# A vision-transformer layer: output weights taken out of the values, softmax on half of the heads of two tiles, p times v ahead of the next scores

**Profiler page.** One profiled execution on the slowest core, in us unless ns is written; L12 is line 12 of the kernel. 1 busy time (PEld: TensorE's weight loads), 2 busy tenths in 40 slices (PEclk: granted clock), 3 DMA queues, 4 the chain that ended last, 5 costly groups with the idle time before them and its releaser, 6 DMA issues.

```text
span 1058.5 us, 29152 instructions
## 1 busy us (share of the span) xinstructions
PE 1026.3 (97%) x10511; PEld 941.5 (89%) x10511; DVE 823.6 (78%) x2325; ACT 778.0 (73%) x1624; POOL 229.3 (22%) x255
## 2 busy tenths in 40 slices
PE   8899999999999999999999999996699999999998
PEld 4799999999989999999999999985699999999997
DVE  0677877787777778877877888877588888888887
ACT  1577777777777787777777777776488888888885
POOL 2132222333222233332222333224000000000000
PEclk9999999999999999999999999999699999999999
DMA  9870725435260707070625340000011111111111
GB/s 185 162 116 21 106 43 82 67 62 86 42 107 16 116 12 116 12 116 21 105 42 82 59 68 12 12 6 17 16 35 43 47 46 46 46 41 37 43 46 48
DMA packets 114642, 63.09 MB, mean 60 GB/s; under 512 B 90939, under 2 KB 114264, under 8 KB 114520
## 3 DMA queue, kind: packets, MB, share of 16 engines
q1 hardware_dynamic: 114232, 60.98, 31.8%
q10 hardware_dynamic: 288, 0.46, 0.2%
HBM read 48.58 MB, written 12.85 MB: 58 GB/s over the span
## 4 chain that ended last, share of the span: by engine, by line
PE 92%; DVE 4%; ACT 1%; issue 1%; POOL 1%; DMA 0%; DVEq 0%; ACTq 0%
PE bank L779 12%; PE bank L721 10%; PE bank L723 10%; PE bank L722 10%; PE bank L863 8%; PE bank L766 5%; PE bank L827 5%; PE s_ps L840 5%; PE bank L848 4%; PE bank L968 4%; PE bank L828 4%; PE bank L829 4%; PE s_ps L723 2%; PE s_ps L721 2%; PE s_ps L722 2%; PE bank L734 2%
## 5 line engine op out<-in xcount | busy, mean ns | idle before, releaser
L572 ACT ACTIVATE vw<-bank 64x512 f32<-64x512 f32 x294 | 173.6, 591 | 135.3 <-PE bank L829 130.5
L672 ACT ACTIVATE g<-bank,b_col 128x392 f32<-128x392 f32 x256 | 150.8, 589 | 54.1 <-PE bank L723 45.0
L478 POOL TENSOR_TENSOR sm<-sm,smax 128x512 f32<-128x512 f32 x98 | 100.3, 1045 | 400.5 <-DVE smax L1086 400.5
L1273 DVE TENSOR_TENSOR g_lo<-g,g_hi 128x392 fp32r<-128x392 f32 x192 | 108.6, 565 | 54.8 <-ACT g_hi L680 52.2
L779 PE MATMUL bank<-twT,xT 128*128 128x128 f32 x1176 | 147.8, 275 | 1.2 <-ACT xT L563 1.2
L779 PEld LDWEIGHTS bank<-twT,xT 128*128 128x128 f32 x1176 | 138.9, 192 | 2.2 <-ACT xT L563 1.5
L582 ACT ACTIVATE qk<-bank 128x512 f32<-128x512 f32 x196 | 117.2, 598 | 26.5 <-PE bank L723 4.7
L485 POOL TENSOR_TENSOR pe_<-pe_,sinv 128x512 f32<-128x512 f32 x98 | 102.3, 1044 | 119.6 <-DVE sinv L1100 119.6
L721 PE MATMUL bank<-zT_hi,qk_hi 128*128 128x256 f32 x392 | 114.8, 293 | 0.0
L723 PE MATMUL bank<-zT_lo,qk_hi 128*128 128x256 f32 x392 | 110.7, 282 | 0.0
L722 PE MATMUL bank<-zT_hi,qk_lo 128*128 128x256 f32 x392 | 110.6, 282 | 0.0
(11 more groups left out here) (152 smaller groups left out, 2311.3 us busy)
## 6 DMA issues: line engine op xcount, KB each, us to landing
xbuf<-in_x SPq DMA_DIRECT2D x84, 448.0 KB, 10.2
h_dram<-h SPq DMA_DIRECT2D x98, 64.0 KB, 2.1
h_in<-h_dram SPq DMA_DIRECT2D x64, 98.0 KB
out<-o_sb SPq DMA_DIRECT2D x64, 98.0 KB
w_raw<-in_L_ffn_W SPq DMA_DIRECT2D x2, 511.5 KB
w_raw<-in_L_ffn_W SPq DMA_DIRECT2D x2, 448.0 KB
tw_raw<-in_L_tok_w ACTq DMA_DIRECT2D x1, 384.0 KB, 3.4
wq_raw<-in_L_attn_Wq SPq DMA_DIRECT2D x1, 256.0 KB, 8.9
```

The source lines that it names most:

```text
L572: act.activation(vw[q * IMAGES:(q + 1) * IMAGES, e, a, :, :], vw_ps[e][q][a * IMAGES:(a + 1) * IMAGES, :].rearrange("p (t f) -> p t f", f= ...
L672: act.activation(g[:, ring(j, s, halves, 4), :], bank[ring(j, s, halves, 3)][:, 0:PT], ACT.Gelu, bias=b1_col[:, t:t + 1]).then_inc(gelu_do ...
L1273: dve.tensor_tensor(g_lo[:, b, :], g[:, b, :], g_hi[:, b, :].bitcast(F32), ALU.subtract).then_inc(g_ready, 1)
```

**Starting point.**

- median of 3 runs: 1060.48 us (1058.97 to 1061.4)
- profiled execution: 1060.21 us, span 1058.5 us
- TensorE busy (matmul): 1026.3 us, 97%
- VectorE busy: 823.6 us, 78%
- ScalarE busy: 778.0 us, 73%
- GpSimd busy: 229.3 us, 22%
- chain that ended last: TensorE 92%, VectorE 4%
- granted TensorE clock: 0.988

**Computes.**

```python
# x [64,3,224,224]; 16x16 patches -> 196 places, D = 128
h = einsum('bsk,ek->bse', patches, w) + b
# attention with S = the 64 images and B = the 196 places; 8 heads of 64, causal over the images
z = layernorm(h)
q, k, v = z @ Wq.T, z @ Wk.T, z @ Wv.T
scores = where(causal, -1e6, einsum('qbhd,kbhd->qkbh', q, k) / 8)
prob = softmax(scores, axis=1)
h = h + einsum('qkbh,kbhd->qbhd', prob, v).reshape(S, B, 512) @ Wo.T
# then a routed MLP of 6 experts (128 -> 341 -> 128, exact gelu), weighted per image
h = h + sum_e weight[image, e] * (gelu(layernorm(h) @ W1[e] + b1[e]) @ W2[e] + b2[e])
```

**Change tried.** The output weights stay a matrix of their own: the values are z times Wv, 64 columns to a head, one group of three products for each place pair's half a (both tiles' images on the partitions). Queries, keys and scores are laid out so that a softmax pass treats four heads of both tiles, not eight heads of one. p times v is computed transposed, in quarters of 64x64, into `o_ps`; ScalarE evicts it as `oT`, and `attend` multiplies by the output weights. `mix` of duo n-1 stands ahead of the scores of n, `attend` behind the turned z; the embedding's two projections stand together, the last group of keys behind the second transpose of p. VectorE's copies of the values go, and its statistics and the second norm move behind the sums of the softmax.

```diff
-        vw = sb("vw", [P, 2, 2, PAIRS, D], at=one)
+        v = sb("v", [P, 2, HEADS, DH], at=one)
+        oT = sb("oT", [P, 2, PAIRS, P], at=one)
...
-        vo_hi = sb("vo_hi", [P, 2, PAIRS, D], F32R, at=one)
-        vo_lo = sb("vo_lo", [P, 2, PAIRS, D], F32R, at=one)
+        wv_hi = sb("wv_hi", [P, PAIRS, D], F32R, at=one)
+        wv_lo = sb("wv_lo", [P, PAIRS, D], F32R, at=one)
...
-        xT_ps = bank[0:2]
+        xT_ps = [bank[0:2], bank[2:4]]
         kq_ps = bank[0:4]
-        vw_ps = [bank[2:4], bank[0:2]]
+        v_ps, o_ps = bank[0:2], [bank[2], bank[6]]
...
ScalarE
-            def take_vw(n, e, q):
...
-                for a in range(2 if e == 1 else 1):
-                    act.activation(vw[q * IMAGES:(q + 1) * IMAGES, e, a, :, :],
-                                   vw_ps[e][q][a * IMAGES:(a + 1) * IMAGES, :].rearrange("p (t f) -> p t f", f=D),
-                                   ACT.Copy).then_inc(vw_done, 1)
+            def take_v(n, a):
+
+                act.wait_ge(v_ready, n.count(2, a + 1))
+                if a == 0:
+                    until(act, pv_ready, n.count(1, 0))
+                act.activation(v[:, a, :, :], v_ps[a][:, :].rearrange("p (h f) -> p h f", f=DH),
+                               ACT.Copy).then_inc(v_done, 1)
+
+            def take_o(m, e):
+
+                act.wait_ge(pv_ready, m.count(1, 1))
+                until(act, att_ready, m.count(2, e - 1))
+                act.activation(oT[:, e, :, :], o_ps[e][:, :].rearrange("p (t q) -> p t q", q=P),
+                               ACT.Copy).then_inc(oT_done, 1)
...
+                if prev.real():
+                    take_o(prev, 0)
+                    take_o(prev, 1)
                 if n.real():
-                    take_vw(n, 1, 0)
+                    take_v(n, 0)
+                    take_v(n, 1)
                     exponent(n, 0)
-                    take_vw(n, 1, 1)
...
TensorE
-            for i in range(18):
+            for i in range(16):
                 pe.matmul(bank[3][:, :], ident[:, :], mask[:, :, :].rearrange("p h k -> p (h k)"), start=True, stop=True)
...
+            def values(n, a):
...
+                o = v_ps[a][:, :]
+                hi, lo = (zT[:, a, :, :].rearrange("p e k -> p (e k)") for zT in (zT_hi, zT_lo))
+                w_hi, w_lo = (w[:, :, :].rearrange("p t f -> p (t f)") for w in (wv_hi, wv_lo))
+                pe.matmul(o, hi, w_hi, start=True, stop=False)
+                pe.matmul(o, hi, w_lo, start=False, stop=False)
+                pe.matmul(o, lo, w_hi, start=False, stop=True).then_inc(v_ready, 1)
...
-                                k = (e * PAIRS + t) * IMAGES
-                                mm = pe.matmul(s_ps[s, r, k:k + IMAGES], qk[rows, 0, t, e, s], qk[rows, 1, t, e, s],
+                                k = (t * 2 + e) * IMAGES
+                                mm = pe.matmul(s_ps[s, r, k:k + IMAGES], qk[rows, 0, t, a, e, :], qk[rows, 1, t, a, e, :],
                                                start=True, stop=True)
...
+            def mix(m):
+
+                pe.wait_ge(pT_done, m.count(2, 2))
+                pe.wait_ge(v_done, m.count(2, 2))
+                until(pe, oT_done, m.count(2, 0))
+                if m.plus(1).real():
+                    pe.wait_ge(kq_done, m.count(4, 7))
+                for t in range(PAIRS):
+                    for a in range(2):
+                        for e in range(2):
+                            for r in range(2):
+                                keys, s = slice(e * IMAGES, (e + 1) * IMAGES), slice(a * IMAGES, (a + 1) * IMAGES)
+                                mm = pe.matmul(o_ps[e][r * DH:(r + 1) * DH, t * P + a * IMAGES:t * P + (a + 1) * IMAGES],
+                                               v[keys, a, 2 * t + r, :], pT[keys, t // 2, t % 2 * 2 + r, s],
+                                               start=True, stop=True)
+                mm.then_inc(pv_ready, 1)
+
+            def attend(m, e):
+
+                pe.wait_ge(oT_done, m.count(2, e + 1))
...
                 for t in range(PAIRS):
-                    for a in range(2):
-                        s = slice(a * IMAGES, (a + 1) * IMAGES)
-                        mm = pe.matmul(y_ps[s, e * D:(e + 1) * D], pT[:, e, t, s], vw[:, e, a, t, :],
-                                       start=(t == 0), stop=(t == PAIRS - 1))
-                mm.then_inc(pv_ready, 1)
+                    mm = pe.matmul(y_ps[:, e * D:(e + 1) * D], oT[:, e, t, :], woT[:, t, :],
+                                   start=(t == 0), stop=(t == PAIRS - 1))
+                mm.then_inc(att_ready, 1)
 
             def step(n):
                 emb, key, prev, last = n.plus(2), n.plus(1), n.plus(-1), n.plus(-2)
+                if prev.real():
+                    mix(prev)
                 if n.real():
                     scores(n)
-                if prev.real():
-                    mix(prev, 0)
-                    mix(prev, 1)
-                if n.real():
-                    for e in (1, 0):
-                        for q in range(2):
-                            values(n, e, q)
+                    values(n, 0)
+                    values(n, 1)
                 if key.real() and not key.first():
                     turn_z(key)
+                if prev.real():
+                    attend(prev, 0)
+                    attend(prev, 1)
+                if emb.real():
+                    turn_x(emb, 1, 0)
+                    turn_x(emb, 1, 1)
+                if key.first():
+                    turn_weights()
+                if last.real():
+                    turn_z2(last)
                 if emb.real():
                     project(emb, 0)
-                    turn_x(emb, 1, 0)
-                    turn_x(emb, 1, 1)
-                if last.real():
-                    turn_z2(last)
+                    project(emb, 1)
                 if n.real():
                     turn_p(n, 0)
-                if emb.real():
-                    project(emb, 1)
...
                 if key.real():
-                    for i in range(PAIRS):
+                    for i in range(PAIRS - 1):
                         keys(key, i)
                 if n.real():
                     turn_p(n, 1)
+                if key.real():
+                    keys(key, PAIRS - 1)
...
VectorE
-            def move_vw(n, q):
...
-                dve.tensor_copy(vw[q * IMAGES:(q + 1) * IMAGES, 0, 1, :, :],
-                                vw_ps[0][q][IMAGES:P, :].rearrange("p (t f) -> p t f", f=D)).then_inc(vw_moved, 1)
...
             def add_attention(m, e):
 
+                dve.wait_ge(att_ready, m.count(2, 2))
...
                 if prev.real():
                     add_attention(prev, 0)
                     add_attention(prev, 1)
+                if n.real():
+                    sum_and_invert(n, 0)
+                    sum_and_invert(n, 1)
...
+                if prev.real():
                     for e in range(2):
                         dve.wait_ge(h1_done, prev.count(2, e + 1))
                         dve.bn_stats(stats[:, 1, e, :], h1[:, prev.k % 2, e, :]).then_inc(stats_done[1], 1)
-                if n.plus(-2).real():
-                    finish_z2(n.plus(-2))
...
                 finish_z(n.plus(1))
+                if prev.real():
+                    finish_z2(prev)
```

More of the change, by code:

```diff
@@ L197, in build @@
         z = sb("z", [P, 2, D], at=one)
-        zT_hi = sb("zT_hi", [P, 2, P], F32R, at=one)
-        zT_lo = sb("zT_lo", [P, 2, P], F32R, at=one)
-        qk = sb("qk", [P, 2, PAIRS, 2, P], at=one)
+        zT_hi = sb("zT_hi", [P, 2, 2, IMAGES], F32R, at=one)
+        zT_lo = sb("zT_lo", [P, 2, 2, IMAGES], F32R, at=one)
+        qk = sb("qk", [P, 2, PAIRS, 2, 2, IMAGES], at=one)
         sm = sb("sm", [P, 2, HEADS, IMAGES], at=one)
@@ L272, in build @@
             sem("sum_done"), sem("inv_done"), sem("p_ready")
-        pT_ready, pT_done, pv_ready, h1_done = sem("pT_ready"), sem("pT_done"), sem("pv_ready"), sem("h1_done")
+        pT_ready, pT_done, pv_ready, oT_done = sem("pT_ready"), sem("pT_done"), sem("pv_ready"), sem("oT_done")
+        att_ready, h1_done = sem("att_ready"), sem("h1_done")
         h1_saved = [sem("h1_saved0"), sem("h1_saved1")]
@@ L541, in take_weights @@
             def take_weights():
-                for k, scale in enumerate((DH ** -0.5, 1.0)):
-                    act.wait_ge(prep_pe, 4 + k)
-                    act.activation(qk_hi[:, k, :, :], bank[5 + k][:, :].rearrange("p (t e) -> p t e", e=D),
+                for k, (dst, scale) in enumerate(((qk_hi[:, 0, :, :], DH ** -0.5), (qk_hi[:, 1, :, :], 1.0),
+                                                  (wv_hi[:, :, :], 1.0))):
+                    act.wait_ge(prep_pe, 3 + k)
+                    act.activation(dst, w_ps[k][:, :].rearrange("p (t e) -> p t e", e=D),
                                    ACT.Copy, scale=scale).then_inc(prep_hi, 1)
-                for q in range(2):
```

(130 more changed lines are left out.)

19 lines of the change are left out of this document (5 added, 14 removed).

**Predicted.** TensorE was taken to bound the duos: -0.42 us each, times 49, gives -20.6 us; with perhaps 2 us more from last duos, warm-up and weight preparation, less a longer end chain, about -22 us: 1038.5 us, range 1031 to 1050.

**Effect.** The kernel now needs 0.73% more time.

The changed kernel takes 1068.3 us (median of 17 runs, 1063.18 to 1076.59) against 1061.74 us before (17 runs beside it, 1058.9 to 1064.25): ratio 1.0073, 95% interval 1.0053 to 1.0093. It is slower, by 0.7%: a small step, but clear of the noise. The profiled execution took 1074.87 us, among the longer ones; its span is 1073.2 us.

The account below looks back on a forecast made before the run.

Parts of the forecast that it names:

- a gain of 0.42 us in each of 49 duos: Attention duos: -1.40 - 0.81 + 1.79 = -0.42 us, a period of 13.73 us for 14.15, -20.6 us over 49 duos.
- The sum of TensorE's work: Each attention duo: value products save 1.40 us, p times v saves 0.81, products by the output weights add 1.79.
- Halving the value products: Values in each duo: twelve products taking 2.99 us become six taking about 1.59, saving 1.40 us.
- p times v in quarters: Mix in each duo: 32 quarter products, formed like the scores, take 1.09 us in place of 1.90, saving 0.81.
- the product by the output weights: Added in each duo: eight products of 128x128, 1.79 us, reckoned from six in the projection that take 1.34.
- so a duo costs the sum of its TensorE work: Attention duos: every piece of the 14.15 us chain is TensorE's, busy 649.56 of 654 us, so its work sets the period.
- The fear that was named: p times v: quarters not side by side, mix 2.18 us instead of 1.09, period 14.82, about 1093 us; slower given 0.07.

**Why the prediction was wrong.**

The forecast was 1038.5 us within 1031 to 1050, by a gain of 0.42 us in each of 49 duos; measured were 1068.3 us, slower than before by 0.7%.

**The sum of TensorE's work was right.** The forecast duo fell from 14.15 to 13.73 us; measured is 13.62. Halving the value products left 1.59 us, p times v in quarters took 1.09, the product by the output weights 1.79, each as forecast, and the scores came down to 0.93 from 1.09, which the forecast didn't have. With the instructions in time, that is what the kernel takes: with the reloads of the images cut to a sixteenth, 1036.5 us; with p times v as 4 records in place of 64 in the same 1.08 us, 1036.8 us, each 0.2% under the forecast.

**The step that failed is "so a duo costs the sum of its TensorE work".** It took for granted that TensorE's instructions are there when it wants them. It put waiting for instructions at nothing, without a reason; measured are 32.4 us of it, and about 11.8 us of lowered clock with it. The forecast counted microseconds and never records: the change turns 360 records of products and weight loads a duo into 444, and puts 256 of them, 64 records of products and 64 of weight loads for p times v and as many for the scores, side by side in 2.02 us.

**The main cause: TensorE runs out of instructions while the images are loaded.** Its instructions come as packets of 16,384 bytes, 256 at a time, over transfer engines that the loads of the images keep full for about 15 us at a time. With the reloads of the images cut to a sixteenth, a packet starts 0.87 us after a block has begun, in the median, and takes 0.9 to 1.6 us (why 7 of 75 started over 4 us behind, in long blocks that ended without a wait, isn't known). In the changed kernel TensorE goes on 1.3 to 1.7 us behind the landing that ends a wait. The kernel before never used up a block in less than 6.6 us, which leaves room for a late packet: in 8 of its 60 blocks between 60 and 650 us the packet started over 4 us behind the block, and it waited 0.7 us in all. The changed one has 17 blocks of under 5 us, the shortest 2.29. When a load stands in the way, as from 149.57 us on, the packet of the next block starts at 156.00, 5.5 us after the running block has begun; that one was used up at 153.99, and TensorE stands still until 158.88, in the middle of the scores. Such waits add up to 32.4 us, and all 15 stand at a block's edge. Without the load traffic they are 4.7 us; with 60 records of products a duo fewer, 0; and the kernel before, given only a second set of scores, waits 30.9 us.

The Trainium skill, in "Runtime: NRT & Kernel Launch", section "Instruction fetch mechanics", says that a sequencer fetches its stream in 16 KiB blocks of 256 instructions over a DMA queue of its own while the current block runs. The trace agrees on the block (every wait stands at the same remainder of 256) and on the fetching of the next one alone (at 73 of 75 beginnings of a block no packet beyond that block had landed). The same section of the Trainium skill holds the fetch to be hidden, since an engine dispatches more slowly than blocks are filled; here the measurement decides otherwise, at 256 records in 2.02 us under a load. The Trainium skill, in "DMA: Bandwidth & Descriptors", adds in the section "Queues, rings and completion order" that a transfer engine takes turns between its queues packet by packet; no run here shows the turns, only that a packet started 5.5 us behind the block's beginning, where the median with small reloads is 0.87.

**The clock took the rest.** At six of the seven longer waits, not at that of 1.99 us at 320.19, the granted clock falls to 0.50, that is 1.2 GHz, for 3.4 or 6.8 us; the fall comes within the wait, at its end, or once 1.7 us behind it. Busy time in those stretches of the changed kernel (us, PE busy, PEld, DVE, ACT, POOL, granted clock, DMA share, GB/s):

```profile
115.80:119.20 3.40, 3.40 (x16) 3.40 (x17) 0.00 (x0) 0.45 (x2) 0.28 (x1) 0.50 1.02 157
156.70:163.50 6.80, 4.62 (x25) 3.82 (x26) 2.47 (x4) 1.63 (x4) 1.92 (x2) 0.50 1.20 178
361.50:368.30 6.80, 5.68 (x23) 4.88 (x24) 2.47 (x4) 2.50 (x5) 2.04 (x2) 0.50 1.20 178
477.60:481.00 3.40, 3.40 (x16) 3.01 (x15) 1.64 (x3) 2.29 (x5) 2.04 (x2) 0.50 0.00 0
566.30:569.70 3.40, 3.13 (x11) 2.74 (x12) 0.00 (x0) 1.45 (x4) 0.00 (x0) 0.50 1.20 183
624.30:631.10 6.80, 3.40 (x20) 2.60 (x21) 2.47 (x4) 0.60 (x1) 0.70 (x1) 0.50 1.02 155
sum 30.60, PE 23.64 PEld 20.45 DVE 9.06 ACT 8.93 POOL 6.99; mean PE 3.94 PEld 3.41 DVE 1.51 ACT 1.49 POOL 1.16
```

TensorE is busy 23.64 us there at half the rate, which by estimate costs about 11.8 us (a value product of 0.43 us in place of 0.23 shows the rate). The account closes: the profiled execution's span of 1073.2 us is 40.6 over that with the small reloads (1032.6); 27.7 us are waits (32.4 less 4.7), 11.8 the clock, 1.1 is left. The profiled execution is one of the longer ones; the median has about 6.6 us less to explain. Against the kernel before, the duos gain 49 x 0.53 = 26 us, and waits and clock take some 43 back in that execution.

**The fear that was named was the wrong one.** The prediction's way to slower was that the quarters might not run side by side; they do, 64 records in 1.09 us. It is just that they do that makes the stream dense.

**Dense or merely long?** Without loads in the way, it is the dense rows. With the small reloads the mean is 32.6 records per us in every duo, but the waits aren't everywhere: all seven end blocks that were used up in 3.75 us or less, of which there are eleven between 60 and 700 us, and no longer block ends in one. Under the loads, waits come behind longer blocks too. Of the changed kernel's 15 waits, eight, 22.3 us together, end such short blocks too; the other seven, 10.2 us, end blocks of 5.8 to 8.1 us, whose packets started 5.0 to 6.0 us behind the block. The one wait of the kernel before is of this second kind (a block of 7.6 us, its packet 5.1 us late). With the same instructions and loads, but p times v moved behind the values, so that these stand between it and the scores, the shortest block is 3.71 us and the waits are 4.5 us. That duo is also 7% longer, so how much of this comes from the mean, 30.5 records per us in place of 32.6, isn't shown.

**What to carry to other kernels.**

Where an engine is the limit, count its instructions as well as its microseconds: a change that swaps few long instructions for many short ones of the same duration isn't free once a block of 256 is used up in a few microseconds and large loads run at the same time. "Issue" waits in the middle of a row of like instructions, all at one remainder of the engine's instruction count by 256 (its semaphore waits counted too), are the sign; one such wait of 0.7 us was already there in the kernel before. What was tried here: fewer, larger instructions left no wait (in a run that leaves p times v out, so it shows the effect and no finished kernel); loads issued in smaller portions left 17.8 us of waits in place of 32.4, and the change then gains 0.8%; keeping dense rows apart left 4.5 us, but cost more in the order of work.

**What was not expected of the hardware.**

The scores cost 1.09 us behind the transposes of the image patches and 0.93 us directly behind p times v, another row of quarters. A late packet of instructions is paid twice: the wait of 4.88 us at 153.99 came with 6.8 us at half the clock, from 156.7 us on. And the changed kernel's times spread over 13.4 us in 17 runs (1063.18 to 1076.59), where four runs with p times v as two whole products spread over 1.6; that the packets' lateness differs from run to run would fit, but only one execution was profiled.
